# Second layer norm and router inside the first attention's loop

**Profiler page.** One profiled execution on the slowest core, in us unless ns is written; L12 is line 12 of the kernel. 1 busy time (PEld: TensorE's weight loads), 2 busy tenths in 40 slices (PEclk: granted clock), 3 DMA queues, 4 the chain that ended last, 5 costly groups with the idle time before them and its releaser, 6 DMA issues.

```text
span 592.9 us, 14211 instructions
## 1 busy us (share of the span) xinstructions
PE 423.5 (71%) x4774; PEld 349.8 (59%) x4774; DVE 469.8 (79%) x1026; ACT 309.8 (52%) x745; POOL 182.5 (31%) x279
## 2 busy tenths in 40 slices
PE   3688784921999999999993130898888886177283
PEld 2577773911899999999992020576666664132141
DVE  2588887778588888888884887479999996989882
ACT  2476775610334343434340661589999996365650
POOL 5011110001222221212112778247767760000043
PEclk9999997555899999999998555569989995589776
DMA  8165551300121211111114531000000000000022
GB/s 257 77 229 206 190 200 45 115 19 18 38 62 63 62 62 62 62 62 62 62 53 148 176 107 54 19 10 19 19 18 18 18 1 0 0 2 0 0 72 71
DMA packets 26520, 40.84 MB, mean 69 GB/s; under 512 B 3840, under 2 KB 21408, under 8 KB 26496
## 3 DMA queue, kind: packets, MB, share of 16 engines
q1 hardware_dynamic: 21552, 29.04, 14.5%
q0 software_dynamic: 4176, 11.41, 6.3%
q10 hardware_dynamic: 768, 0.09, 0.1%
HBM read 31.22 MB, written 9.31 MB: 68 GB/s over the span
## 4 chain that ended last, share of the span: by engine, by line
PE 45%; DVE 26%; issue 10%; ACT 9%; DMA 5%; POOL 1%; DVEq 1%; SPq 0%; ACTq 0%; POOLq 0%
PE ps L606 18%; PE ps L617 9%; DVE nm L1276 4%; ACT region_w L925 3%; DMA region_r<-rows_back,slot_i 2%; ACT region_w L831 2%; ACT region_w L934 2%; PE ps L692 2%; PE ps L570 2%; PE ps L682 2%; DMA xs<-in_x 2%; PE ps L773 2%; DVE region_w L1378 2%; PE ps L523 2%; PE ps L595 2%
## 5 line engine op out<-in xcount | busy, mean ns | idle before, releaser
L606 PE MATMUL ps<-region_r,region_x 128*128 128x128 f16 x1872 | 113.4, 222 | 1.6 <-ACT region_r L855 1.6
L606 PEld LDWEIGHTS ps<-region_r,region_x 128*128 128x128 f16 x1872 | 110.0, 99 | 2.9 <-ACT region_r L855 2.1
L427 POOL DMA_INDIRECT xg_in<-rows_kept,source_i x39 | 37.1, 951 | 181.0 <-PE ps L595 120.8
L925 ACT ACTIVATE region_w<-ps,nm 128x128 f32<-128x128 f32 x256 | 76.2, 421 | 7.4 <-DVE nm L1276 7.4
L859 ACT ACTIVATE region_r<-ps 128x512 f32<-128x512 f32 x39 | 23.3, 598 | 90.3 <-PE ps L606 90.3
L617 PE MATMUL ps<-region_r 128*128 128x256 f16 x468 | 57.5, 273 | 1.7 <-DVE region_r L1201 1.7
L1283 DVE TENSOR_TENSOR region_w<-ps,region_w 128x512 f16<-128x512 f32 x64 | 44.0, 687 | 8.9 <-ACT region_w L934 8.4
L692 PE MATMUL ps<-ident,region_w 128*128 128x128 f32 x256 | 48.2, 319 | 1.4
L1276 DVE TENSOR_REDUCE nm<-ps 128x4 f32<-128x512 f32 x64 | 43.5, 681 | 6.5 <-PE ps L682 6.5
L617 PEld LDWEIGHTS ps<-region_r 128*128 128x128 f16 x468 | 44.1, 98 | 6.4 <-DVE region_r L1218 1.9
L934 ACT CAST region_w<-ps 128x512 f16<-128x512 f32 x64 | 41.7, 651 | 6.7 <-PE ps L692 6.7
(11 more groups left out here) (217 smaller groups left out, 944.1 us busy)
## 6 DMA issues: line engine op xcount, KB each, us to landing
region_x<-in_experts SPq DMA_DIRECT2D x16, 768.0 KB, 4.4
rows_back<-region_r SPq DMA_DIRECT2D x39, 128.0 KB, 1.7
xs<-in_x SPq DMA_DIRECT2D x4, 512.0 KB, 8.6
region_r<-in_ctxT POOLq DMA_DIRECT2D x16, 128.0 KB, 3.4
rows_kept<-region_x SPq DMA_DIRECT2D x16, 128.0 KB, 1.7
region_w<-in_ctxT SPq DMA_DIRECT2D x16, 128.0 KB, 2.1
out_x<-region_r SPq DMA_DIRECT2D x16, 128.0 KB, 1.7
region_w<-in_w_down SPq DMA_DIRECT2D x1, 704.0 KB, 8.1
```

Of the source, the lines that this page charges most:

```text
L427: pool.indirect_dma_start(out=xg_in[:, n % 2, :], in_=rows_kept[:, :], out_offset=None, in_offset=bass.IndirectOffsetOnAxis(ap=source_i[:, ...
L606: last = mm(bank(1 + 2 * k.p + n // HC)[:, n % HC * P:(n % HC + 1) * P], w[:, c, n * P:(n + 1) * P], xgT[:, k.p, (a + c) * P:(a + c + 1) * P],
L925: last = act.activation(pr1[:, s % 2, j * P:(j + 1) * P], bank(4 + s)[:, j * P:(j + 1) * P], ACT.Exp, bias=nm1[:, s, j:j + 1])
```

**Starting point.**

| | before |
|---|---|
| time, median of 3 runs | 602.43 us (601.27 to 603.38) |
| the profiled execution's own time | 594.82 us |
| its span | 592.9 us |
| PE busy | 423.5 us (71%) |
| DVE busy | 469.8 us (79%) |
| ACT busy | 309.8 us (52%) |
| POOL busy | 182.5 us (31%) |
| chain that ended last | PE 45%, DVE 26%, issue 10%, ACT 9%, DMA 5% |

**Computes.**

```python
def _layernorm(x, axis=-1, eps=1e-05):
    m = jnp.mean(x, axis=axis, keepdims=True)
    v = jnp.var(x, axis=axis, keepdims=True)
    return (x - m) / jnp.sqrt(v + eps)
...
    # _L0_xattn_ref: one head, causal
    q = jnp.einsum('bsd,dh->bsh', query, w_q)
    k = jnp.einsum('bsd,dh->bsh', key, w_k)
    v = jnp.einsum('bsd,dh->bsh', value, w_v)
    scores = jnp.einsum('bqh,bkh->bqk', q, k) * scale
    scores = jnp.where(causal, scores, -jnp.inf)
    out = jnp.einsum('bqk,bkh->bqh', jax.nn.softmax(scores, axis=-1), v)
...
    # _L0_ffn_ref: 8 experts, the best 2 of each token
    scores = jnp.einsum('btd,ed->bte', x, gate_w)
    topk_scores, topk_idx = jax.lax.top_k(scores, TOP_K)
    topk_probs = jax.nn.softmax(topk_scores, axis=-1)
...
    x = x + _L0_xattn_ref(_layernorm(x), ctx_1024, ctx_1024, w_q, w_k, w_v, 1)
    x = x + _L0_ffn_ref(_layernorm(x), w12, w3, gate_w)
    x = x + _L1_xattn_ref(ctx_1024, _layernorm(x), ctx_1024, Wk, Wq, Wv)
    x = x + _L1_ffn_ref(_layernorm(x), clip_x, clip_down, w_gate, w_up, w_down)
```

**Change tried.**

- The second norm and the router become steps of the first attention's loop. The statistics of each tile are joined on VectorE (`bn_aggr`), GpSimd forms `(var + eps) ** -0.5`, VectorE normalises into a buffer of its own (`xr`), ScalarE casts the high half, and GpSimd forms the low half. The loop's pipeline is six tiles deep instead of four.
- GpSimd issues the stores of the rows, from four buffers that are used in turn, instead of SyncE from sixteen.
- For the first and the last norm too, 1/sqrt is a power on GpSimd; the first one's statistics are worked up in four parts, as `x` arrives. The norm before the second attention keeps the square root on ScalarE.
- PSUM is dealt anew: the query products and the values have one bank each instead of two, and the second norm's transposes and the router one each.
- On VectorE, ScalarE and GpSimd the loop is unrolled in full.

The steps `b_transposes`, `router`, `b_norm`, `b_high`, `b_xcopy` and `b_route` keep their work and move into the loop.

```diff
+        xr, xrT = take([2, D]), take([D])
+        rsc = sb("rsc", [P, T, E])
+        halves = sb("halves", [P, 2, 6])
+        moment, ve2, rstd2 = sb("moment", [P, 2, 2]), sb("ve2", [P, 2]), sb("rstd2", [P, 2])
+        minus_half = sb("minus_half", [P, 1])
...
         take = Carve(region_x)
         raw = take([2, HALF])
-        take = Carve(region_x)
-        rows = take([T, 2 * D], f16)
+        rows = take([4, 2 * D], f16)
...
-            def keep(k):
-                sp.wait_ge(b_lo, k.t + 1)
-                sp.dma_start(rows_kept[bass.ts(k.t, P), :], rows[:, k.t, :]).then_inc(kept, 16)
-
-            steps(sp, T, [(0, keep)])
...
-            steps(pool, T, [(2, load_context)])
+            load_context(Tile(0, 0, 0))
+            load_context(Tile(1, 1, 0))
+            for n in range(4):
+                some = slice(n * T // 4, (n + 1) * T // 4)
+                pool.wait_ge(ln_mv, n + 1)
+                nc.gpsimd.tensor_tensor(rstd[:, some], var_eps[:, some],
+                                        minus_half[:, :].to_broadcast([P, T // 4]), ALU.pow).then_inc(ln_pw, 1)
+
+            def later_context(k):
+                if not isinstance(k.t, int) or k.t >= 2:
+                    load_context(k)
+
+            def a_rstd(k):
+                pool.wait_ge(a_mv, k.t + 1)
+                nc.gpsimd.tensor_scalar(ve2[:, k.p:k.p + 1], moment[:, k.p, 1:2], EPS, None, ALU.add).then_inc(a_ve, 1)
+                pool.wait_ge(a_ve, k.t + 1)
+                nc.gpsimd.tensor_tensor(rstd2[:, k.p:k.p + 1], ve2[:, k.p:k.p + 1], minus_half[:, :],
+                                        ALU.pow).then_inc(a_pw, 1)
+
+            def b_low(k):
+                r = k.t % 4
+                pool.wait_ge(b_hi, k.t + 1)
+                nc.gpsimd.tensor_tensor(rows[:, r, D:2 * D], xr[:, k.p, :], rows[:, r, 0:D],
+                                        ALU.subtract).then_inc(b_lo, 1)
+                pool.wait_ge(b_lo, k.t + 1)
+                pool.dma_start(rows_kept[k.t * P:(k.t + 1) * P, :], rows[:, r, :]).then_inc(kept[r], 16)
+
+            steps(pool, T, [(2, a_rstd), (1, b_low), (6, later_context)], peel=T)
...
+            pool.wait_ge(ln_mv, 5)
+            nc.gpsimd.tensor_tensor(rstd, var_eps, minus_half[:, :].to_broadcast([P, T]), ALU.pow).then_inc(ln_pw, 1)
...
-                        last = mm(bank(2 + k.p)[:, m * P:(m + 1) * P], m0[:, c, m * P:(m + 1) * P],
+                        last = mm(bank(2)[:, m * P:(m + 1) * P], m0[:, c, m * P:(m + 1) * P],
...
                 pe.wait_ge(ctx_loaded[k.p], (k.half + 1) * 16)
+                at_least(pe, a_vl, k.t)
                 for c in range(DC):
-                    mm(bank(4 + k.p)[:, 0:D], ctT[:, k.p, c, :], wv[:, c, :],
+                    mm(bank(3)[:, 0:D], ctT[:, k.p, c, :], wv[:, c, :],
                        start=(c == 0), stop=(c == DC - 1))
...
-            steps(pe, T, [(0, attend), (2, projections), (1, prob_transpose), (3, transposes), (2, scores)])
-
-
-            pe.wait_ge(a_fin, T)
-
             def b_transposes(k):
                 pe.wait_ge(b_xn, k.t + 1)
                 for c in range(DC):
-                    last = nc.tensor.transpose(bank(k.p)[:, c * P:(c + 1) * P],
-                                               xn[:, k.p, c * P:(c + 1) * P], ident[:, :])
+                    last = nc.tensor.transpose(bank(6)[:, c * P:(c + 1) * P],
+                                               xr[:, k.p, c * P:(c + 1) * P], ident[:, :])
                 last.then_inc(b_tr, 1)
 
             def router(k):
                 pe.wait_ge(b_f, k.t + 1)
-                at_least(pe, b_rc, k.t - 1)
+                at_least(pe, b_rc, k.t)
                 for c in range(DC):
-                    last = mm(bank(2 + k.p)[:, 0:E], xT[:, k.p, c * P:(c + 1) * P], gwT[:, c, :],
+                    last = mm(bank(7)[:, 0:E], xrT[:, c * P:(c + 1) * P], gwT[:, c, :],
                               start=(c == 0), stop=(c == DC - 1))
                 last.then_inc(b_r, 1)
 
-            steps(pe, T, [(1, b_transposes), (0, router)])
+            steps(pe, T, [(0, router), (2, attend), (1, b_transposes), (4, projections), (3, prob_transpose),
+                          (5, transposes), (4, scores)])
...
-            def roots(n):
-                act.wait_ge(ln_ve, n + 1)
-                act.activation(root, var_eps, ACT.Sqrt).then_inc(ln_root, 1)
-
-            roots(0)
...
-            steps(act, T, [(1, exps), (2, qk_copy), (2, v_copy), (1, pt_copy), (3, transposed),
-                           (2, weights_high)])
-
-            roots(1)
-
-            nc.scalar.preload_act_table(ACT.Exp)
-
             def b_high(k):
                 act.wait_ge(b_xn, k.t + 1)
-                act.copy(rows[:, k.t, 0:D], xn[:, k.p, :]).then_inc(b_hi, 1)
+                at_least(act, kept[k.t % 4], k.t // 4 * 16)
+                act.copy(rows[:, k.t % 4, 0:D], xr[:, k.p, :]).then_inc(b_hi, 1)
+
+            def b_xcopy(k):
                 act.wait_ge(b_tr, k.t + 1)
-                at_least(act, b_r, k.t - 1)
-                act.copy(xT[:, k.p, 0:D], bank(k.p)[:, 0:D]).then_inc(b_f, 1)
-
-            steps(act, T, [(0, b_high)])
+                at_least(act, b_r, k.t)
+                act.copy(xrT[:], bank(6)[:, 0:D]).then_inc(b_f, 1)
+
+            steps(act, T, [(1, b_high), (3, exps), (4, qk_copy), (1, b_xcopy), (4, v_copy), (3, pt_copy),
+                           (5, transposed), (4, weights_high)], peel=T)
...
+            def moments(some):
+                a, b, c, sq = [v[:, some] for v in (ln_a, ln_b, ln_c, root)]
+                me, mo, ve, vo = [stat[:, some, i] for i in (1, 4, 2, 5)]
+                tt(a, me, mo, ALU.add)
+                tt(b, me, mo, ALU.subtract)
+                link(tt(c, ve, vo, ALU.add))
+                ts(mean[:, some], a, 0.5, None, ALU.mult)
+                link(tt(sq, b, b, ALU.mult))
+                link(ts(b, c, 1.0 / D, EPS, ALU.mult, ALU.add))
+                return stt(var_eps[:, some], sq, 0.25, b, ALU.mult, ALU.add)
+
+            def rstds(sem_name, count):
 
                 dve.wait_ge(sem_name, count)
-                me, mo, ve, vo = stat[:, :, 1], stat[:, :, 4], stat[:, :, 2], stat[:, :, 5]
-                tt(ln_a, me, mo, ALU.add)
-                tt(ln_b, me, mo, ALU.subtract)
-                link(tt(ln_c, ve, vo, ALU.add))
-                ts(mean, ln_a, 0.5, None, ALU.mult)
-                link(tt(root, ln_b, ln_b, ALU.mult))
-                link(ts(ln_b, ln_c, 1.0 / D, EPS, ALU.mult, ALU.add))
-                stt(var_eps, root, 0.25, ln_b, ALU.mult, ALU.add).then_inc(ln_ve, 1)
-                dve.wait_ge(ln_root, n + 1)
+                moments(slice(0, T)).then_inc(ln_ve, 1)
+                dve.wait_ge(ln_root, 1)
...
-            for t in range(T):
-                if t % (T // 4) == 0:
-                    dve.wait_ge(x_loaded[t // (T // 4)], 16)
-                nc.vector.bn_stats(stat[:, t, :], xs[:, t, :]).then_inc(st0, 1)
+            for n in range(4):
+                dve.wait_ge(x_loaded[n], 16)
+                for t in range(n * T // 4, (n + 1) * T // 4):
+                    nc.vector.bn_stats(stat[:, t, :], xs[:, t, :]).then_inc(st0, 1)
+                dve.wait_ge(st0, (n + 1) * T // 4)
+                moments(slice(n * T // 4, (n + 1) * T // 4)).then_inc(ln_mv, 1)
...
             def a_norm(k):
+                dve.wait_ge(ln_pw, 4)
                 at_least(dve, a_tr, k.t - 1)
                 normalise(xn[:, k.p, :], k).then_inc(a_xn, 1)
...
+                nc.vector.bn_stats(halves[:, k.p, :], xs[:, k.t, :]).then_inc(a_fin, 1)
+                dve.wait_ge(a_fin, k.t + 1)
+                nc.vector.bn_aggr(moment[:, k.p, :], halves[:, k.p, :]).then_inc(a_mv, 1)
...
-            steps(dve, T, [(4, a_norm), (0, a_finish), (2, a_v_low), (2, a_mask), (2, weights_low)])
-            rstds(1, a_fin, T)
-
-
             def b_norm(k):
+                dve.wait_ge(a_pw, k.t + 1)
                 at_least(dve, b_tr, k.t - 1)
                 at_least(dve, b_lo, k.t - 1)
-                normalise(xn[:, k.p, :], k).then_inc(b_xn, 1)
+                ts(xr[:, k.p, :], xs[:, k.t, :], moment[:, k.p, 0:1], rstd2[:, k.p:k.p + 1],
+                   ALU.subtract, ALU.mult).then_inc(b_xn, 1)
 
             def b_route(k):
                 dve.wait_ge(b_r, k.t + 1)
-                nc.vector.tensor_copy(rsc[:, k.t, :], bank(2 + k.p)[:, 0:E]).then_inc(b_rc, 1)
-
-            def b_low(k):
-                dve.wait_ge(b_hi, k.t + 1)
-                tt(rows[:, k.t, D:2 * D], xn[:, k.p, :], rows[:, k.t, 0:D], ALU.subtract).then_inc(b_lo, 1)
-
-            steps(dve, T, [(3, b_norm), (2, b_low), (0, b_route)])
+                nc.vector.tensor_copy(rsc[:, k.t, :], bank(7)[:, 0:E]).then_inc(b_rc, 1)
+
+            steps(dve, T, [(1, b_norm), (6, a_norm), (2, a_finish), (4, a_v_low), (4, a_mask), (0, b_route),
+                           (4, weights_low)], peel=T)
...
-            rstds(3, c_fin, T)
```

(67 more changed lines are left out.)

**Outcome.** The edit cost 6.4% of the run time.

| | before | after |
|---|---|---|
| time, median of 4 runs | 601.85 us | 633.53 us |
| ratio | | 1.0638 (95% interval 1.0584 to 1.0693) |
| the profiled execution's own time and its span | 594.82, 592.9 us | 631.4, 628.5 us |
| last low half of a weight slice starts (VectorE) | 92.86 us | 146.09 us |
| last router score is copied out | 120.90 us | 157.29 us |

By the medians the kernel became 31.7 us slower. The ratio compares fast runs alone, while the medians of the kernel before take in slow ones, which is why 633.53 over 601.85 gives only 1.0526.

A forecast was written before the change was run, and what follows sets the result against it. The prediction took VectorE to set the pace before, and a ring across engines within one step after; 40 us more, less 18 and less 2, is plus 20 us: 622 us, within 609 to 641 (slower 0.87).

The forecast's parts named there:

- a ring within one pass: First attention's merged loop: norm, transposes, projections, value copies, high half, low half, next norm close within one step of 7.7 us.
- the case that the ring does not bind: Merged loop: slack in the ring, a step costs only VectorE's added 0.8 us, kernel 592 us; chance of faster 0.11.
- The loop's loss: Merged loop: second norm and weights together in twelve steps, each 3.3 us longer, 40 us more.
- a lower clock for a half idle TensorE: TensorE in the merged loop: a lower granted clock stretches the projections and the time passes 635 us; no separate chance given.
- What the second loop's removal gives back: From the last weight slice to the router's end: second loop and its rooting go, 18 us off the path.
- this drain: Behind the last weight slice, to the router's end: about 10 us, an estimate, is left after the change.
- the 2 us that the forecast gave for dropping the square root on ScalarE: At the start and before the last stage: dropping ScalarE's square root saves about 2 us.

**Why the prediction was right, and which of its terms were mis-sized.**

**The main cause was right.** The loss comes from a ring within one pass. In the order that the change gives, TensorE does the second norm's transposes ahead of the projections of the pass; the norm stands on VectorE behind the low half of the weights of the pass before; the low half needs ScalarE's high half, which comes behind the copies of what TensorE made in the pass. In a pass at the full clock the chain of waits runs through just these steps and back to its start in 7.32 us, although no engine has more than 4.55 us of work in it; before, a pass took 4.45 us. With the norm moved one place, ahead of the low half, and nothing else of the changed kernel touched, the passes took 5.36 us and the kernel 594.69 us, 0.9972 of the kernel before. With VectorE's order kept and the second norm's steps last on TensorE and ScalarE, they took 5.60 us and the kernel 1.0076 of it. So the ring, and not the added work or GpSimd's part in it, turned a change that would have kept the time into a loss of 31.7 us. The added work costs 0.9 us a pass (5.36 against 4.45), close to the 0.8 that the forecast named for the case that the ring does not bind, with 592 us as its time; the other 3.07 us of a pass (8.43 less 5.36), 39.9 us in the thirteen passes that hold both the norm and the weights, come and go with the ring.

**The loop's loss was mis-sized: 40 us forecast, 51.7 measured in the profiled executions.** The forecast had twelve steps of 7.7 us where 4.4 were, which is 3.3 us each. Three things were off:

- the ring at the full clock is 7.32 us, not 7.7. From the norm's start to that of the projections it takes 0.73 us (82.62 to 83.35), where 0.9 were put in, since the records of the transposes and the projections overlap; from there to the end of the low half it takes 6.67 us (83.35 to 90.02), where 6.8 were; and the next norm's record begins 0.08 us ahead of that end;
- thirteen passes are slowed, not twelve, since the first one with a second norm is slowed as a whole. Thirteen times the difference of 7.32 and 4.45 us is 37 us. That this lies near the forecast's 40 is in part luck, since a step too long and a count too small cancel;
- the clock. The forecast had a lower clock for a half idle TensorE as a possibility that would take the time past 635 us, and left it out of the sum. It came, though the time stayed at 633.53: the granted clock was full (1.00, 2.4 GHz) in four of the thirteen passes; in the other nine it was 0.65 to 0.81 in the mean, part of each at the half clock (1.2 GHz), and those took 8.6 to 9.6 us. Thirteen times 1.1 us (8.43 less 7.32) is 14.4 us. With idle gaps of TensorE filled with useless matmuls all passes ran at 1.00, the thirteen took 94.9 us in place of 109.6, the span was 16.0 us shorter, and the kernel took 618.57 us, 1.0444 of the kernel before in place of 1.0638. That shows the clock's share, and that the clock falls for the idle time that the ring leaves TensorE.

The Trainium skill, "TensorE: Matmul & The Clock Gate", section "HAM oscillation — how this bites in real kernels", tells of a kernel whose bursts of matmuls are parted by waits, and whose clock falls to half and comes back again and again. The trace agrees in kind: passes at 1.00 and passes at 0.65 to 0.81 alternate within one loop. The gaps of TensorE were 1.1 and 1.7 us each in a pass at the full clock.

**What the second loop's removal gives back was about right:** 18 us forecast, 16.8 measured. From the last weight slice to the end of the router it took 28.0 us, and now 11.2; the forecast had put this drain at about 10.

**The power on GpSimd does not save the 2 us that the forecast gave for dropping the square root on ScalarE; where it replaces the roots, time is lost.** Ahead of the last stage one power on GpSimd takes longer, 2.94 us, than the square root on ScalarE with the reciprocal and the Newton step on VectorE, 1.4 us (502.98 to 504.34). VectorE in the kernel before, from the last statistics to the first use:

```profile
501.42 0.43 DVE L1302 BATCH_NORM_STATS2 stat<-xs 128x6 f32<-128x256 f32 x1 [0.83 <-POOL xs L475]
...
503.25 0.25 DVE L1018 RECIPROCAL ln<-ln 128x16 f32<-128x16 f32 x1 [0.28 <-ACT ln L795]
...
504.87 1.38 DVE L1331 TENSOR_SCALAR region_x<-xs,ln 128x256 f32<-128x256 f32 x4
```

GpSimd and VectorE in the changed kernel:

```profile
535.73 2.94 POOL L510 TENSOR_TENSOR ln<-ln,minus_half 128x16 f32<-128x16 f32 x1 [1.66 <-DVE ln L1033]
```

```profile
534.11 0.43 DVE L1324 BATCH_NORM_STATS2 stat<-xs 128x6 f32<-128x256 f32 x1 [0.83 <-POOL xs L503]
...
538.71 0.17 DVE L1346 TENSOR_SCALAR sig<-sig 128x2 f32<-128x2 f32 x1 [3.06 <-POOL ln L510]
...
539.20 1.38 DVE L1355 TENSOR_SCALAR region_x<-xs,ln 128x256 f32<-128x256 f32 x4
```

From the last statistics to the first normalised tile it was 3.45 us (501.42 to 504.87) and is 5.09 us (534.11 to 539.20), 1.6 us more; VectorE waits 3.06 us for one power on 16 columns. At the start the first low half comes 1.5 us later too (28.61 against 27.06): the statistics are worked up in four parts, about 0.9 us on VectorE for each, and the last power (1.01 us) comes behind them. From the first statistics to the first normalised tile it takes 10.54 us (9.38 to 19.92) where it was 9.45 (9.63 to 19.08). The rest of the 1.5 us lies behind that tile and is not the power's: from there to the first low half it took 8.69 us where it was 7.98, but 8.03 with the same start and the second norm's steps last on TensorE and ScalarE.

The forecast of 622 us was thus 11.5 us too low. Between the spans of the profiled executions the difference is larger: 20 us were forecast and 35.6 measured. Of these 15.6 us the loop makes up 11.7, because the ring was priced at the full clock; the drain makes up 1.2; the last 2.7 are the 2 us that were not saved, with 1.5 lost ahead of the thirteen passes and 0.8 won behind the router.

Not settled: with the norm moved, the router ends 4.3 us earlier than in the kernel before (116.6 against 120.9 us), and the time differs by no measurable amount. In the profiled executions the rest of the span took 476.4 against 472.0 us, at a mean granted clock of 0.80 against 0.82; the power ahead of the last stage is a part of it, and the remainder was not followed up. Nor was this: in the changed kernel it took 376.8 us from the end of the router to the last statistics ahead of the last stage where it was 380.5, and 94.4 us from there to the end where it was 91.5, of which the power explains 1.6.

**What to carry to other kernels.**

When steps are merged into a software pipeline, follow one pass around all engines: if an instruction at the head of one engine's list needs one that stands, on another engine, behind the last work of the pass before, the pass costs the sum of the chain and not the busiest engine's work. The cure is the place in the list, not less work: an instruction that others wait for goes ahead of a long one that nobody in the pass waits for, or its users go to the end of their lists with a tile of lead. And in this kernel the ring cost twice: the pass of 7.32 us at the full clock took 8.6 to 9.6 where the waiting TensorE was granted 0.65 to 0.81. So price such a pass at both levels.

**What was not expected of the hardware.**

- The time of a power on GpSimd grew with its columns: 0.57 us for 128x1, 1.01 us for 128x4, 2.94 us for 128x16. For one column it is cheap; for sixteen it was dearer than ScalarE's square root of 0.21 us with VectorE's reciprocal and four short operations behind it.
- Passes with the same instructions ran at granted clocks from 0.65 to 1.00 within one loop, though TensorE's longest gap in a pass at the full clock was 1.7 us. Eight useless matmuls a pass held it at 1.00 and shortened the span by 16.0 us.
